# Macaron block (FFN, attention, FFN) on 8 cores: s spread by a product, centred weights in two halves, fewer filler products, the middle weights on GpSimd, and new orders

## The chip, the cores and the metric

One Trainium2 chip, all 8 cores, one launch. Core 2b+h has the queries of half h of batch entry b; the cores exchange nothing. The metric is the device time of the slowest core in microseconds. Engine names are those of the profile: PE is TensorE's matmuls, PEld its weight loads, DVE is VectorE, ACT is ScalarE, POOL is GpSimd, SP is SyncE.

## The reference

x has shape (4, 1024, 128). With LN(x) = (x - mean) / sqrt(var + 1e-5) over the last axis, three blocks follow each other:

```python
x = x + 0.5 * ffn(LN(x), k0, k1, k2, s0, s1, s2)
x = x + attn(LN(x), Wq, bq, Wk, bk, Wv, bv, Wo, bo)
x = x + 0.5 * ffn(LN(x), k0, k1, k2, s0, s1, s2)
# ffn: w(k) = where(k, 1, -1)
h = concatenate([x, -x]);  h = s0 * (h @ w(k0));  h = 2 * relu(h)
h = s1 * (h @ w(k1));  h = 2 * relu(h);  h = s2 * (h @ w(k2))
# attn: qk = q k^T, theta = 0.5 + 0.2 sigmoid(qk) + 0.15 tanh(qk) + 0.1 relu(qk)
# out = softmax(theta) v, then the output projection Wo, bo
```

The hidden widths are 512 and 512. The scales s0, s1, s2 are inputs, so their signs are not known ahead.

## The kernel before, in words

A core holds 8 tiles of 128 tokens: tiles 0 to 3 are its own (its queries), tiles 4 to 7 the other half of the batch entry (keys and values only). The work goes in units of two tiles: units 0 to 3 in the first FFN and in the attention's keys and values, units 4 and 5 (tiles 0 to 3 again) in the second FFN. In the code `g` is a unit, `p` half of the hidden channels, `j` a tile, `h` a half of the keys.

The mean and the scale of the layer norm are taken out of the FFN: `w0` is the first weight matrix with its columns centred, made by one product over each half of k0 (`centred_weights`, L982, two matmuls of 512 columns) and turned to SBUF by ScalarE with the sign of s0 as its scale (`first_weights`, L401). `w1` is made of k1 in four parts t = 0 to 3 (`middle_weights`): parts 1 and 0 on VectorE (L627), parts 3 and 2 on GpSimd (L359). Both use the columns of `sign_2n`. Every large product is split in a high and a low part (`HI`, `LO`): ScalarE writes the high part of an activation (`x_high`, L413; `hidden`, L417), VectorE the rest (`x_low`, L653; `hidden`, L657), and TensorE multiplies both.

Start of the kernel. `s_col` is loaded from the 3 scales as a broadcast to 128 partitions by ScalarE's queue (L399), behind k0 (L398). VectorE waits for it and makes `ge0`, `sign_w0`, two columns of `sign_2n`, and `sign` (L619 to L625, five operations). SyncE's queue has, in order, the first two pieces of x (L292, L293), k1 in two pieces (L294, L295), the second half of x (L296), the attention weights, b, k2, bo. TensorE first runs 40 filler products of zeros (`keep_warm(40, 7)`, L1079), then transposes unit 0, runs 6 fillers, the centring product, transposes unit 1, and waits for `first_weights_done`. Then come `layer_0(0, 1)`, 8 fillers, `layer_0(0, 0)`, and the dense part.

Each engine runs its own list in order, written out by hand: which unit's step comes next on TensorE, ScalarE, VectorE and GpSimd, with a semaphore for every kind of step. The orders at the top of the file (`X_TRANSPOSES`, `LAYER_0`, ..., `X2`) are only the positions that the waits count. PSUM has 8 banks, and tables beside the orders (`X_BANK`, `Z1_BANK`, ...) say which step uses which.

The stages in order of time: the start (to the first `layer_0`, L1001), the first FFN (`layer_1`, L1010, is its bulk; `layer_2`, L1020), keys, values and queries (L1045, L1049, L1054), scores (L1054), three VectorE passes for each pair of key half and tile (`relu_max` L709, `shift_add` L714, `add_full` L719), transposes of theta (L1068), exponentials (L455), products with the values (`attend`, L1073), the join of both halves (L724 to L740), and the second FFN, whose unit 5 goes by token in its last layer (`layer_2_by_token`, L1030) so that the end has no transpose. Two DMAs store the output.

Of the kernel before, what the change touches and what calls it, by code (L numbers as in the profile page):

```python
# [71 lines left out]
W0_BANK, WO_BANK, W_QUERY_BANK, W_VAL_BANK = 7, 6, 7, 1  # L72
X_BANK = (4, 3, 3, 0, 7, 1)
Z1_BANK = ((1, 5), (4, 6), (6, 1), (4, 0), (6, 0), (2, 0))
Z2_BANK = ((2, 7), (5, 3), (3, 1), (7, 0), (3, 7), (5, 1))
Y_BANK = (6, 4, 0, 4, 7, None)
Y_TILE_BANK = (2, 6)
FFN_T_BANK = (6, 2, 0, 2, 4, None)
KEY_BANK = (3, 6, 0, 3)
VALUE_BANK = (1, 5, 3, 0)  # L80
QUERY_BANK = (1, 4)
SCORE_BANK = ((2, 6, 0, 7), (6, 2, 1, 5))
THETA_BANK = ((2, 6, 1, 4), (6, 4, 7, 3))
ATT_BANK = ((0, 1, 7, 0), (6, 3, 5, 1))
# [7 lines left out]
def macaron_kernel(nc, x, w, b, bo, k0, k1, k2, s, out):  # L92
# [10 lines left out]
    BYTE = 2.0 ** 9  # L103
# [8 lines left out]
    with ExitStack() as ctx:  # L112
# [11 lines left out]
        b_col = sb("b_col", [P, 3, 1])  # L124
        s_col = sb("s_col", [P, 3])
# [15 lines left out]
        ge0 = sb("ge0", [P, 2])  # L141
        sign = sb("sign", [P, 2])
        sign_w0 = sb("sign_w0", [P, 1])
        sign_2n = sb("sign_2n", [P, 2])
# [37 lines left out]
        ge0_done = sem("ge0_done")  # L182
        signs_done = sem("signs_done")
        w0_ps = sem("w0_ps")
        first_weights_done = sem("first_weights_done")
# [28 lines left out]
        normalised = sem("normalised")  # L214
# [24 lines left out]
        x2_done = sem("x2_done")  # L239
        z2_ps = sem("z2_ps")  # L240
# [4 lines left out]
        middle_dve = sem("middle_dve")  # L245
# [25 lines left out]

        def key_ps(g):
            return bank[KEY_BANK[g]][:, 0:PAIR]

# [33 lines left out]
        def _(pool):  # L308
            def constants():
                nc.gpsimd.memset(centre[:, 0, :], -1.0 / D).then_inc(const_step, 1)  # L310
                nc.gpsimd.memset(centre[:, 1, :], 1.0 / D).then_inc(const_step, 1)
                pool.wait_ge(const_step, 2)
                nc.gpsimd.affine_select(out=centre[:, 0, :], in_=centre[:, 0, :], compare_op=ALU.not_equal,
                                        fill=1.0 - 1.0 / D, base=0, pattern=[[-1, P]], channel_multiplier=1)
                nc.gpsimd.affine_select(out=centre[:, 1, :], in_=centre[:, 1, :], compare_op=ALU.not_equal,
                                        fill=1.0 / D - 1.0, base=0, pattern=[[-1, P]],
                                        channel_multiplier=1).then_inc(centre_done, 1)
# [11 lines left out]
            def magnitudes():  # L329
                nc.gpsimd.tensor_tensor(mag[:, 0:2], s_col[:, 0:2], sign[:], ALU.mult).then_inc(mag_step, 1)  # L330
# [3 lines left out]
                nc.gpsimd.tensor_scalar(ffn_scale[:], mag[:, 2:3], s_col[:, 2:3], 2.0 * 2.0 * 2.0 * 0.5,  # L334
# [24 lines left out]
            def middle_weights(t):  # L359
                nc.gpsimd.tensor_scalar(w1[:, t, :, :], k1_u8[:, t, :].rearrange("p (m i) -> p i m", i=T2),  # L360
                                        sign_2n[:, 0:1], sign_2n[:, 1:2], ALU.mult,
                                        ALU.add).then_inc(middle_pool, 1)
# [6 lines left out]
            pool.wait_ge(signs_done, 1)  # L369
            magnitudes()  # L370
            pool.wait_ge(k1_in[1], 16)
            middle_weights(3)
            middle_weights(2)
            pool.wait_ge(k2_in, 16)
            last_weights()
            token_factor(0)
            pool.wait_ge(aggregates_done, nth(AGGREGATES, 3, 0))
            token_factor(3)
            pool.wait_ge(aggregates_done, nth(AGGREGATES, 1, 0))
            token_factor(1)  # L380
            pool.wait_ge(aggregates_done, nth(AGGREGATES, 2, 0))
            token_factor(2)
            pool.wait_ge(aggregates_done, nth(AGGREGATES, 1, 1))
            reciprocal_std(1)
            pool.wait_ge(aggregates_done, nth(AGGREGATES, 0, 1))
            reciprocal_std(0)
            pool.wait_ge(aggregates_done, nth(AGGREGATES, 3, 1))
            reciprocal_std(3)
            pool.wait_ge(aggregates_done, nth(AGGREGATES, 2, 1))
            reciprocal_std(2)  # L390
            pool.wait_ge(aggregates_done, nth(AGGREGATES, 5, 2))
            token_factor(5)
            pool.wait_ge(aggregates_done, nth(AGGREGATES, 4, 2))
            token_factor(4)

        @block.scalar
        def _(act):
            act.dma_start(k0_u8[:], k0.rearrange("(a p) f -> p a f", p=P)).then_inc(k0_in, 16)  # L398
            act.dma_start(s_col[:], s.rearrange("(a i) -> a i", a=1).to_broadcast([P, 3])).then_inc(s_in, 16)  # L399

            def first_weights():  # L401
                nc.scalar.activation(w0[:].rearrange("p t m -> p t m"),  # L402
                                     bank[W0_BANK][:].rearrange("p (m t) -> p t m", t=T1), ACT.Copy,
                                     scale=sign_w0[:, 0:1]).then_inc(first_weights_done, 1)
# [62 lines left out]
            act.wait_ge(signs_done, 1)  # L467
            act.wait_ge(w0_ps, 1)
            first_weights()
            act.wait_ge(x_ps, nth(X_TRANSPOSES, 1))  # L470
            x_high(1)
            act.wait_ge(z1_ps, nth(LAYER_0, 0, 1))
            h1_high(0, 1)
            act.wait_ge(z1_ps, nth(LAYER_0, 0, 0))
            h1_high(0, 0)
            act.wait_ge(x_ps, nth(X_TRANSPOSES, 2))
            x_high(2)
# [3 lines left out]
            h1_high(1, 1)  # L481
            act.wait_ge(z1_ps, nth(LAYER_0, 3, 1))
            h1_high(3, 1)
            act.wait_ge(z2_ps, nth(LAYER_1, 0, 1))
            h2_high(0, 1)
            act.wait_ge(z2_ps, nth(LAYER_1, 0, 0))
            h2_high(0, 0)
            h1_high(2, 0)
            act.wait_ge(z1_ps, nth(LAYER_0, 3, 0))
            h1_high(3, 0)  # L490
            act.wait_ge(z1_ps, nth(LAYER_0, 2, 1))
            h1_high(2, 1)
# [7 lines left out]
            ffn_out(1)  # L500
            act.wait_ge(z2_ps, nth(LAYER_1, 3, 1))
# [824 lines left out]
```

## Time and profile before

| | us |
|---|---|
| median of 3 runs | 74.77 (74.55 to 76.47) |
| the profiled execution | 74.76 |
| span of its slowest core, core 3 | 73.0 |
| spans of the other cores | 71.9 to 72.5 |
| time of the profiled execution outside that span | 1.76 |

In the profile's rows a group is one line of the code, one engine and one operation; a row of the timeline begins with its start in us from the start of the core's span, and with how long it took from the start of its first to the end of its last instruction. The idle time before it, and what ended that, stands in square brackets. Matmuls overlap each other, so a row of many matmuls is shorter than their number times the duration of one. "us to landing" is the time from the issue of a DMA until its data is there.

### The profile page before, as it was taken

How to read it: one execution, taken by the hardware profiler on the slowest of the kernel's cores; microseconds unless marked ns; L12 is line 12 of the kernel's file. 1: busy time of each engine (PE TensorE's matmuls, PEld its weight loads, DVE VectorE, ACT ScalarE, POOL GpSimd, SP SyncE). 2: the span in 40 equal slices, each digit the busy share in tenths (PEclk: the TensorE clock that was granted, in tenths of full speed). 3: DMA queues.
4: the chain of work that ended last, by engine and by line, in shares of the span. 5: the costliest groups of instructions: out<-in, count | busy, mean ns of one | idle time of the engine just before them, and what ended most of it. 6: DMA issues, size and time to landing. Idle time of an engine off the chain costs nothing.

```text
span 73.0 us, 1412 instructions; the slowest of 8 cores (71.9 to 73.0 us)
## 1 busy us (share of the span) xinstructions
PE 65.7 (90%) x529; PEld 61.4 (84%) x529; DVE 53.6 (74%) x163; ACT 37.8 (52%) x85; POOL 15.4 (21%) x45
## 2 busy tenths in 40 slices
PE   4994399999999999999997789999999989999960
PEld 4992399999999999998764579899998689999950
DVE  0033749999962197999999999999999997406460
ACT  0601567157613223896249999888865524333500
POOL 5300597057051004400440000000000000840000
PEclk9999999999999999999999999999999999999999
DMA  0706900000000000000000000000000000000003
GB/s 2 206 8 224 279 2 9 0 0 0 0 0 0 0 13 0 0 0 0 0 0 4 0 0 0 9 0 0 0 0 0 0 0 0 9 0 0 0 9 135
DMA packets 2390, 1.66 MB, mean 23 GB/s; under 512 B 464, under 2 KB 2256, under 8 KB 2384
## 3 DMA queue, kind: packets, MB, share of 16 engines
q1 hardware_dynamic: 1968, 1.44, 6.5%
q10 hardware_dynamic: 416, 0.13, 0.7%
q8 instruction: 4, 0.07, 0.3%
q14 instruction: 2, 0.02, 0.1%
HBM read 1.31 MB, written 0.26 MB: 22 GB/s over the span
## 4 chain that ended last, share of the span: by engine, by line
PE 66%; DVE 18%; DMA 8%; issue 2%; ACT 2%; ACTq 1%
PE bank L1010 31%; PE bank L1073 9%; DMA s_col<-s_dram 8%; PE bank L1001 8%; PE bank L1020 7%; DVE terms L709 5%; PE bank L1068 4%; DVE terms L714 3%; DVE terms L719 2%; PE bank L1040 2%; DVE x_sb L671 2%; PE bank L1054 1%; DVE xn L694 1%; PE bank L1030 1%; DVE h L660 1%
## 5 line engine op out<-in xcount | busy, mean ns | idle before, releaser
L1010 PE MATMUL bank<-h,w 128*128 128x256 f32 x192 | 25.1, 281 | 0.4 <-DVE h L660 0.4
L1010 PEld LDWEIGHTS bank<-h,w 128*128 128x128 f32 x192 | 23.5, 188 | 0.6 <-DVE h L660 0.6
L660 DVE SCALAR_TENSOR_TENSOR h<-bank,h 128x512 fp32r<-128x512 f32 x24 | 16.2, 686 | 8.4 <-ACT h L419 8.2
L419 ACT ACTIVATE h<-bank 128x512 fp32r<-128x512 f32 x24 | 13.7, 598 | 16.8 <-PE bank L1010 11.4
L1001 PE MATMUL bank<-xn_t,w 128*128 128x256 f32 x48 | 7.3, 286 | 2.1 <-ACT w L402 2.1
L1001 PEld LDWEIGHTS bank<-xn_t,w 128*128 128x128 f32 x48 | 6.2, 188 | 2.6 <-ACT w L402 2.3
L1073 PE MATMUL bank<-value,p_t 128*128 128x130 f32 x64 | 8.3, 277 | 0.0
L1073 PEld LDWEIGHTS bank<-value,p_t 128*128 128x128 f32 x64 | 7.8, 191 | 0.1
L341 POOL TENSOR_TENSOR token_scale<-mean_var,eps_mhalf 128x2 f32<-128x2 f32 x6 | 1.2, 196 | 30.3 <-DVE mean_var L689 30.1
L1054 PE MATMUL bank<-key_t,query_t 128*128 128x512 f32 x24 | 7.4, 422 | 0.1
L1020 PE MATMUL bank<-h,w 128*128 128x256 f32 x40 | 6.8, 288 | 0.0
L684 DVE BATCH_NORM_STATS2 stats<-x_sb 128x6 f32<-128x128 f32 x20 | 4.7, 280 | 2.7 <-DMA x_sb<-x_dram 2.6
L1079 PE MATMUL bank<-zeros 128*128 128x128 bf16 x54 | 5.3, 280 | 1.0 <-DVE zeros L616 1.0
L447 ACT ACTIVATE tanh_h<-bank 128x512 f32<-128x512 f32 x8 | 4.9, 633 | 1.8 <-DVE terms L709 1.8
L714 DVE SCALAR_TENSOR_TENSOR terms<-terms,row_max,tanh_h 128x512 f32<-128x512 f32 x8 | 5.8, 742 | 0.0
L1079 PEld LDWEIGHTS bank<-zeros 128*128 128x128 bf16 x54 | 4.9, 133 | 1.0 <-DVE zeros L616 1.0
L1020 PEld LDWEIGHTS bank<-h,w 128*128 128x128 f32 x40 | 5.4, 188 | 0.0
L1068 PE MATMUL bank<-ident,terms 128*128 128x128 f32 x32 | 4.6, 278 | 0.8 <-DVE terms L719 0.7
L455 ACT ACTIVATE p_t<-bank 128x512 f32<-128x512 f32 x8 | 4.6, 603 | 1.4 <-PE bank L1068 1.3
L719 DVE SCALAR_TENSOR_TENSOR terms<-tanh_f,terms 128x512 f32<-128x512 f32 x8 | 5.3, 680 | 0.0
L1068 PEld LDWEIGHTS bank<-ident,terms 128*128 128x128 f32 x32 | 3.6, 141 | 1.7 <-DVE terms L719 1.6
L451 ACT ACTIVATE tanh_f<-bank 128x512 f32<-128x512 f32 x8 | 4.9, 629 | 0.2 <-DVE terms L709 0.2
(83 smaller groups left out, 84.1 us busy)
## 6 DMA issues: line engine op xcount, KB each, us to landing
x_sb<-x_dram SPq DMA_DIRECT2D x2, 128.0 KB, 3.1
k_u<-k_dram SPq DMA_DIRECT2D x2, 128.0 KB, 5.8
x_sb<-x_dram SPq DMA_DIRECT2D x1, 256.0 KB, 6.0
w_raw<-w_dram SPq DMA_DIRECT2D x1, 256.0 KB, 6.3
out_dram<-x_sb SPq DMA_DIRECT2D x2, 128.0 KB, 1.7
k_u<-k_dram ACTq DMA_DIRECT2D x1, 128.0 KB, 3.1
k_u<-k_dram SPq DMA_DIRECT2D x1, 64.0 KB, 5.7
bo_wide<-bo_dram SPq DMA_DIRECT2D x1, 64.0 KB, 4.8
```

Of the source, the lines that this page charges most:

```text
L419: nc.scalar.activation(out_ap, z, ACT.Relu).then_inc(done, 1)
L447: nc.scalar.activation(tanh_h[:, place(h, j) % 4, :], score_ps(h, j), ACT.Tanh, scale=0.5).then_inc(tanh_half_done, 1)
L660: nc.vector.scalar_tensor_tensor(out_ap, z, 0.0, high.bitcast(F32), ALU.max, ALU.subtract).then_inc(done, 1)
L714: nc.vector.scalar_tensor_tensor(terms[:, h, j, :], terms[:, h, j, :], row_max[:, h, j:j + 1], tanh_h[:, place(h, j) % 4, :], ALU.subtract ...
L719: nc.vector.scalar_tensor_tensor(terms[:, h, j, :], tanh_f[:, place(h, j) % 4, :], K_TANH / (K_SIGMOID / 2), terms[:, h, j, :], ALU.mult, ...
L1001: last = nc.tensor.matmul(bank[Z1_BANK[g][p]][:, i * PAIR:(i + 1) * PAIR], w0[:, 2 * p + i, :], xn_t[:, slot(g), part, :], start=(part == ...
L1010: last = nc.tensor.matmul(z, w1[:, t, i, :], h1[:, slot(g), part, t, :], start=(part == HI and bool(at & START)), stop=(part == LO and boo ...
L1020: last = nc.tensor.matmul(bank[Y_BANK[g]][:, 0:PAIR], w2[:, t, :], h2[:, slot(g), part, t, :], start=(part == HI and bool(at & START)), st ...
L1054: last = nc.tensor.matmul(out_ap, lhs(a), rhs(c), start=(n == 0), stop=(n == 2))
L1068: last = nc.tensor.transpose(theta_ps(h, j)[:, cols], terms[:, h, j, cols], ident[:])
L1073: last = nc.tensor.matmul(att_ps(h, j), p_t[:, place(h, j) % 4, t * P:(t + 1) * P], value[:, h * NJ + t, :], start=(t == 0), stop=(t == NJ ...
L1079: nc.tensor.matmul(bank[b_][:, 0:P], zeros[:], zeros[:], start=True, stop=True)
```

## The change

1. s is loaded in one piece of three numbers to one partition by SyncE's queue, second after the first piece of x. TensorE spreads it to 128 partitions by a product with a row of ones (`spread_s`), and VectorE reads it from PSUM.
2. One VectorE operation gives `half_sign` (+0.5 or -0.5 for s0 and s1) in place of five; `keep_s` copies s to SBUF. The middle weights are (k - 0.5) * half_sign; the constant factors move into `centre` and into `ffn_scale`.
3. The centring product is done in two halves of the output tiles, each in a bank of its own, with a strided view of k0 as the moving operand; ScalarE turns the first half into `w0`, VectorE the second.
4. Fillers: 40, 6 and 8 become 17, 5 and 2.
5. All four parts of w1 are made on GpSimd, in the order 0, 1, 2, 3. The first piece of k1 goes to ScalarE's queue, in the place of s.
6. All orders and all bank tables are new. Each engine runs the same steps for the same units, apart from those above.

```diff
-            sp.dma_start(k1_u8[:, 0:2, :], k1_d[:, 0:2, :]).then_inc(k1_in[0], 16)
+            sp.dma_start(s_row[:], s.rearrange("(a i) -> a i", a=1)).then_inc(s_in, 16)
...
             act.dma_start(k0_u8[:], k0.rearrange("(a p) f -> p a f", p=P)).then_inc(k0_in, 16)
-            act.dma_start(s_col[:], s.rearrange("(a i) -> a i", a=1).to_broadcast([P, 3])).then_inc(s_in, 16)
+            act.dma_start(k1_u8[:, 0:2, :], k1_d[:, 0:2, :]).then_inc(k1_in[0], 16)
...
-            def signs_first():
-                nc.vector.tensor_scalar(ge0[:], s_col[:, 0:2], 0.0, 2.0, ALU.is_ge, ALU.mult).then_inc(ge0_done, 1)
-            def signs():
-                nc.vector.tensor_scalar(sign_w0[:], ge0[:, 0:1], BYTE, -BYTE, ALU.mult, ALU.add)
-                nc.vector.tensor_scalar(sign_2n[:, 0:1], ge0[:, 1:2], 2.0, -2.0, ALU.mult, ALU.add)
-                nc.vector.tensor_scalar(sign_2n[:, 1:2], ge0[:, 1:2], -1.0, 1.0, ALU.mult, ALU.add)
-                nc.vector.tensor_scalar(sign[:], ge0[:], -1.0, None, ALU.add).then_inc(signs_done, 1)
...
+            def half_signs():
+                nc.vector.tensor_scalar(half_sign[:], bank[S_BANK][:, 0:2], 0.0, 0.5, ALU.is_ge,
+                                        ALU.subtract).then_inc(half_signs_done, 1)
+            def keep_s():
+                nc.vector.tensor_copy(s_col[:], bank[S_BANK][:, 0:3]).then_inc(s_kept, 1)
+            def first_weights(i):
+                nc.vector.tensor_scalar(w0[:, 2 * i:2 * i + 2, :], w0_ps_ap(i), half_sign[:, 0:1], None,
+                                        ALU.mult).then_inc(first_weights_dve, 1)
...
+            def spread_s():
+                nc.tensor.matmul(bank[S_BANK][:, 0:3], ones_row[:], s_row[:], start=True, stop=True).then_inc(s_ps, 1)
-            def centred_weights():
+            def centred_weights(i):
                 for a in range(2):
-                    last = nc.tensor.matmul(bank[W0_BANK][:], centre[:, a, :], k0_u8[:, a, :].bitcast(FP8),
+                    last = nc.tensor.matmul(w0_ps_ap(i), centre[:, a, :],
+                                            k0_u8[:, a, :].bitcast(FP8).rearrange("p (m t) -> p t m", t=T1)[
+                                                :, 2 * i:2 * i + 2, :],
                                             start=(a == 0), stop=(a == 1))
```

The start of GpSimd's, VectorE's and TensorE's lists after the change:

```python
# GpSimd
wait(s_kept); magnitudes(); wait(k1_in[0]); middle_weights(0); middle_weights(1)
wait(k1_in[1]); middle_weights(2); middle_weights(3); wait(k2_in); last_weights()
# VectorE
zero_operand(); ones_row_fill(); wait(s_ps); half_signs(); keep_s(); statistics(0, 0)
wait(x_high 0); x_low(0); wait(w0_ps 2); first_weights(1); wait(x_high 1); x_low(1)
h1_low(0, 0); h1_low(0, 1); x_low(3); statistics(1, 0); h1_low(1, 0); ...
# TensorE
keep_warm(17, 7); wait(x_in[0]); transpose_pair(0); wait(s_in); spread_s()
wait(k0_in); centred_weights(0); centred_weights(1); keep_warm(5, 7)
wait(x_in[1]); wait(s_kept); transpose_pair(1)
wait(x_low 0, first_weights_act 1); layer_0(0, 0); wait(first_weights_dve 1); layer_0(0, 1)
keep_warm(2, 4); wait(x_low 1); layer_0(1, 0); layer_0(1, 1)
wait(h1_low (0, 0), middle_pool 1); layer_1(0, [(3, 0)]); wait(x_in[2]); transpose_pair(3)
layer_1(0, [(0, 0)]); transpose_pair(2); wait(middle_pool 2); layer_1(0, [(3, 1), (0, 1)])
wait(middle_pool 4, h1_low (0, 1)); layer_1(0, [(0, 3), ...])
```

In the attention, before, the last theta of tiles 2 and 3 come first and all 8 pairs are added before the first join; afterwards tiles 0 and 1 are joined (`join_halves`, `attention_out`) before `shift_add(1, 2)` and `add_full(1, 2)`, unit 4 goes first into the second FFN, and unit 5 second. Of VectorE's list around the scores, after the change:

```python
residual(2); key_low(1); statistics(2, 1); query_low(0); aggregate(2, 1); residual(3); query_low(1)
statistics(3, 1); relu_max(0, 0); normalise(2); aggregate(3, 1); relu_max(0, 3); relu_max(0, 1)
shift_add(0, 0); normalise(3); add_full(0, 0); key_low(2); ...
```

TensorE's list there is `scores(0, 0)`, `scores(0, 3)`, `scores(0, 1)`, `transpose_keys(2)`, `values(1, 0)`, `values(0, 1)`, `transpose_keys(3)` (which waits for `normalise(3)`), `values(2, 0)`, `scores(0, 2)`, and so on.

## Rows read from the trace of the kernel before

**Rows 1.** The cores: span, mean granted clock.

```profile
core 1: 72.5 us, clock 0.995
core 2: 72.4 us, clock 1.000
core 3: 73.0 us, clock 1.000
...
core 6: 71.9 us, clock 1.000
```

**Rows 2.** Chain that ended last, core 3: start, us, what.

```profile
1.22 5.88 DMA s_col<-s_dram
...
7.13 0.18 DVE ge L619
...
7.71 0.70 ACT w L402
...
8.46 0.73 PE bank L1001 x4
9.19 0.46 PE bank L1079 x8
...
30.45 0.71 PE bank L1010 x6
...
70.22 0.60 DVE x_sb L678 x2
```

**Rows 3.** Timeline of the start, core 2.

```profile
3.09 0.49 DVE L684 BATCH_NORM_STATS2 stats<-x_sb 128x6 f32<-128x128 f32 x2 [2.17 <-DMA x_sb<-x_dram]
...
5.22 0.63 PE L973 MATMUL bank<-ident,x_sb 128*128 128x128 f32 x2
...
5.89 0.38 ACT L414 ACTIVATE xn_t<-bank 128x256 fp32r<-128x256 f32 x1 [2.86 <-PE bank L973]
...
6.30 0.42 DVE L654 TENSOR_TENSOR xn_t<-bank,xn_t 128x256 fp32r<-128x256 f32 x1 [2.44 <-ACT xn_t L414]
...
6.64 0.16 DVE L619 TENSOR_SCALAR ge<-s_col 128x2 f32<-128x2 f32 x1
...
7.96 0.74 PE L1001 MATMUL bank<-xn_t,w 128*128 128x256 f32 x4 [0.88 <-ACT w L402]
```

**Rows 4.** Windows of PE, core 3: stretch, length, busy (matmuls), granted clock, DMA.

```profile
4.00:4.50 0.50, 0.50 (x8) 1.00 0.01 0
4.50:5.00 0.50, 0.50 (x10) 1.00 0.00 0
```

**Rows 5.** Timeline, core 1: the fillers and the centring product.

```profile
0.98 4.45 PE L1079 MATMUL bank<-zeros 128*128 128x128 bf16 x40 [0.98 <-DVE zeros L616]
...
6.29 0.96 PE L984 MATMUL bank<-k_u,centre 128*128 128x512 fp8e4 x2
```

**Rows 6.** DMA issues, core 3: KB each, median us from issue to landing.

```profile
x_sb<-x_dram SPq DMA_DIRECT2D x2, 128.0 KB, 3.1
k_u<-k_dram SPq DMA_DIRECT2D x2, 128.0 KB, 5.8
...
out_dram<-x_sb SPq DMA_DIRECT2D x2, 128.0 KB, 1.7
k_u<-k_dram ACTq DMA_DIRECT2D x1, 128.0 KB, 3.1
```

**Rows 7.** Groups by form: busy us, mean ns of one, idle before.

```profile
L660 DVE SCALAR_TENSOR_TENSOR h<-bank,h 128x512 fp32r<-128x512 f32 x24 | 16.2, 686 | 8.4 <-ACT h L419 8.2
...
L719 DVE SCALAR_TENSOR_TENSOR terms<-tanh_f,terms 128x512 f32<-128x512 f32 x8 | 5.3, 680 | 0.0
...
L360 POOL TENSOR_SCALAR w<-k_u,sign_2n 128x512 fp32r<-128x512 uint8 x2 | 1.5, 764 | 0.1
...
L628 DVE TENSOR_SCALAR w<-k_u,sign_2n 128x512 fp32r<-128x512 uint8 x2 | 1.1, 541 | 0.1
```

**Rows 8.** Windows of three stages, core 3: PE, PEld, DVE, ACT, POOL busy (instructions).

```profile
8.46:31.15 22.69, 22.69 (x198) 22.65 (x199) 17.26 (x51) 10.74 (x22) 9.04 (x20) 1.00 0.03 7
31.15:53.50 22.35, 21.13 (x149) 18.09 (x148) 22.24 (x62) 17.95 (x47) 1.78 (x4) 1.00 0.00 1
53.50:70.30 16.80, 16.32 (x135) 15.68 (x134) 11.28 (x39) 6.71 (x14) 2.33 (x6) 1.00 0.00 1
```

More of the change, by code:

```diff
@@ L846, in _ @@
             aggregate(2, 1)
-            dve.wait_ge(reciprocal_stds, nth(RECIPROCAL_STDS, 3))
-            normalise(3)
-            dve.wait_ge(scores_ps, nth(SCORES, 0, 2))
-            relu_max(0, 2)
+            dve.wait_ge(ffn_ps, nth(FFN_TRANSPOSES, 3))
+            residual(3)
+            dve.wait_ge(query_high_done, nth(QUERY_HIGH, 1))
+            query_low(1)
+            dve.wait_ge(residual_done, nth(RESIDUALS, 3))
+            statistics(3, 1)
             dve.wait_ge(scores_ps, nth(SCORES, 0, 0))
@@ L862, in _ @@
+            relu_max(0, 1)
+            dve.wait_ge(tanh_half_done, nth(TANH_HALF, 0, 0))
+            shift_add(0, 0)
+            dve.wait_ge(reciprocal_stds, nth(RECIPROCAL_STDS, 3))
+            normalise(3)
+            dve.wait_ge(shift_add_done, nth(SHIFT_ADD, 0, 0))
+            add_full(0, 0)
+            dve.wait_ge(key_high_done, nth(KEY_HIGH, 2))
+            key_low(2)
+            shift_add(0, 1)
+            dve.wait_ge(scores_ps, nth(SCORES, 0, 2))
+            relu_max(0, 2)
             dve.wait_ge(key_full_done, nth(KEY_FULL, 3))
@@ L863, in _ @@
             key_low(3)
-            dve.wait_ge(key_full_done, nth(KEY_FULL, 2))
-            key_low(2)
-            dve.wait_ge(scores_ps, nth(SCORES, 0, 1))
-            relu_max(0, 1)
-            dve.wait_ge(tanh_half_done, nth(TANH_HALF, 0, 3))
-            shift_add(0, 3)
-            dve.wait_ge(scores_ps, nth(SCORES, 1, 3))
-            relu_max(1, 3)
-            dve.wait_ge(tanh_full_done, nth(TANH_FULL, 0, 3))
-            dve.wait_ge(shift_add_done, nth(SHIFT_ADD, 0, 3))
-            add_full(0, 3)
@@ L904, in _ @@
-            maximum_step(2)
+            shift_add(0, 2)
+            maximum_step(0)
             dve.wait_ge(shift_add_done, nth(SHIFT_ADD, 1, 0))
@@ new lines, in _ @@
+            pe.wait_ge(h1_low_done, nth(H1_LOW, 1, 0))
+            layer_1(1, [(1, 0, START)])
+            layer_0(3, 0)
+            layer_1(0, [(2, 1)])
+            pe.wait_ge(h1_low_done, nth(H1_LOW, 1, 1))
+            layer_1(1, [(3, 1, START)])
+            layer_1(0, [(2, 0, STOP | DONE)])
+            layer_1(1, [(3, 0), (3, 3), (1, 2)])
+            pe.wait_ge(w_in, 16)
+            transpose_wo()
+            layer_1(0, [(1, 3, START)])
+            pe.wait_ge(x_low_done, nth(X_LOW, 2))
@@ L1133, in _ @@
[L1133 to L1143 removed]
+            layer_2(0, [(0, START)])
@@ new lines, in _ @@
+            layer_2(2, [(0, START)])
+            layer_1(3, [(2, 3), (2, 1, STOP | DONE)])
+            pe.wait_ge(h2_low_done, nth(H2_LOW, 2, 1))
+            layer_2(2, [(2,), (3,), (1, STOP | DONE)])
+            pe.wait_ge(normalised_dve, nth(NORMALISED_DVE, 1))
+            transpose_keys(1)
+            fold_value()
+            pe.wait_ge(w_query_low, 1)
+            queries(0)
+            pe.wait_ge(ffn_out_done, nth(FFN_OUT, 2))
+            transpose_ffn(2)
+            pe.wait_ge(h2_low_done, nth(H2_LOW, 3, 0))
@@ new lines, in _ @@
+            transpose_keys(2)
+            values(1, 0)
+            values(0, 1)
+            pe.wait_ge(normalised_dve, nth(NORMALISED_DVE, 3))
+            pe.wait_ge(value_done, nth(VALUE_OUT, 1))
+            transpose_keys(3)
+            pe.wait_ge(value_done, nth(VALUE_OUT, 0))
+            values(2, 0)
+            scores(0, 2)
+            values(2, 1)
+            pe.wait_ge(key_full_done, nth(KEY_FULL, 3))
+            pe.wait_ge(key_low_done, nth(KEY_LOW, 2))
+            values(3, 1)
@@ new lines, in _ @@
+            pe.wait_ge(x2_done, nth(X2, 2))
+            transpose_tile(5, 0)
+            layer_1(4, [(3, 1), (0, 2), (0, 1), (3, 3), (3, 0, STOP)])
+            pe.wait_ge(x_low_done, nth(X_LOW, 5))
+            layer_0(5, 0)
+            layer_1(4, [(0, 3, STOP | DONE)])
+            layer_0(5, 1)
+            layer_1(4, [(2, 3, START), (2, 2), (2, 0), (2, 1, STOP | DONE)])
+            pe.wait_ge(h1_low_done, nth(H1_LOW, 5, 0))
+            layer_1(5, [(0, 0, START), (3, 1, START), (0, 1)])
```

885 lines of the change are left out of this document (425 added, 460 removed).

## The prediction, made before the changed kernel ran

> **What bounds the kernel now.** I read the cores first, then the chain that ended last, then the start on other cores, then the windows of three stages. The cores end at 71.9 to 73.0 us [rows 1]. On the slowest, core 3, the chain begins with the load of s_col (5.88 us), goes over the sign operations and first_weights, and reaches layer_0 at 8.46 [rows 2]. From there it is almost all PE: 22.69 of 22.69 us busy until 31.15, where layer_1 of units 0 to 3 ends (30.45 + 0.71 [rows 2]); then DVE is the full one (22.24 of 22.35 us) until the last theta at 53.5, then PE again (16.32 of 16.80) [rows 8]. So nothing ahead of 8.46 is hidden: what the start loses, the end loses. The cores bear it out. Core 3 needs 73.0 - 8.46 = 64.5 us after its first layer_0, core 2 needs 72.4 - 7.96 = 64.4 [rows 1, 3].
>
> Why layer_0 starts at 8.46 or 7.96 differs. On core 2 s_col is no cause: its x had landed by 3.09, but the transposes start at 5.22, after the 40 fillers, x_high is at 5.89, x_low at 6.30, and the sign operations stand right behind it at 6.64 [rows 3]. There the fillers bound the start. On core 3 only, s came later still (7.1).
>
> A second thing is to be seen: the clock. The column of the granted clock reads 1.00 throughout, but the 40 fillers take 4.45 us on core 1 (111 ns each) [rows 5], and eight of the same kind later take 0.46 us (58 ns each) [rows 2]. These are TensorE's two levels, 1.2 and 2.4 GHz. On core 3 the count in half a microsecond rises at about 4.6 us, after 3.6 us of unbroken fillers [rows 4]; on core 1 the centring product at 6.29 still takes 0.96 us for two matmuls of 512 columns, so the rise came at about 7.0, after 6.0 us of PE work [rows 5]. Now this costs little, since it falls in fillers.
>
> **The start after the change.** I take x landing at 3.5 (3.09 on core 2 [rows 3]; the median is 3.1 us after an issue at 0.73, which gives 3.8 [rows 6]). 17 fillers at 0.11 us from 0.98 end at 2.9, so PE waits for x. The transposes take 0.63, and x_high follows 0.67 after their start [rows 3]: x_high 4.2 to 4.6. For s in one piece no row exists. From below it is 1.7 us (the output's DMA [rows 6]), from above 5.88 as s_col [rows 2], from an issue at 1.15: 2.9 to 7.0. I take the nearest rows, the x pieces of the same queue with 3.1 [rows 6]: 4.25. Then spread_s at 4.25, 0.35 for it and the semaphore, half_signs 0.16 (as L619 [rows 3]), keep_s 0.15, statistics 0.4, x_low 0.4: about 5.7. Beside it PE does the centring product at the low clock in 0.96 [rows 5], to 5.3, 5 fillers (0.55) and the transposes of unit 1 (0.2): 6.0. The second piece of x is now third in its queue (issue about 1.6, landing 4.7) and hidden by this. The conversion is split, 0.69 us on ACT becomes about 0.4 on each of ACT and DVE; DVE's half ends at 6.1, which only layer_0(0,1) needs. The strided view of k0 has no row; I take it at no cost, it is 0 to 1.0 us (the product again). So **layer_0 starts at 5.9**, between 5.3 (s at 3.6) and 8.8 (s at 7.0). That is 2.6 earlier than on core 3 and 2.1 earlier than on core 2.
>
> **What the clock takes back.** Before, 40 fillers led into an unbroken 3.6 to 6.0 us of work ahead of the rise. Now PE stops at 2.9, starts again at 3.5 to 3.9, waits again for s. No row shows the clock after such a start. My estimate puts the rise at the same distance, 3.6 to 6.0 us [rows 4, 5], behind the new start of unbroken work at about 4.3: 7.9 to 10.3, and to 11.9 behind layer_0 (5.9 + 6.0). From 5.9 on PE has work without a gap, and at 1.2 GHz it does half of it, so layer_0's start plus the loss is (5.9 + T) / 2 for a rise at T. The metric is the slowest of 8 cores, so I take T = 10.8 there: (5.9 + 10.8) / 2 = 8.35, against 8.46 before. Most of the front's gain is gone.
>
> The Trainium skill says the same from the other side (TensorE: Matmul & The Clock Gate, Part 1: The HAM clock gate): the default state is throttled, and activity releases it. By it fewer fillers only defer the cost from filler to work. The trace agrees as far as rows 4 and 5 show: low first, high after unbroken work.
>
> **The middle weights.** POOL starts magnitudes when s is kept (5.0), 1.1 us as now (7.76 to 8.86 on core 3), then 4 x 0.764 [rows 7]: 9.2, if k1's pieces have landed (5.8 after issue [rows 6]; the first piece, now second on ACT's queue, 7.0 at the latest, which would make it 10.1). PE needs part 3 after four halves of layer_0, two pairs of transposes and four steps of layer_1. At the high clock that is 5.9 + 3.5 = 9.4, at the low one 10.7 or later. Cost nothing, at worst 0.7. DVE loses 2 x 0.54 [rows 7] and 0.4 of sign operations; it was not full before 27, so nothing comes of it there.
>
> **The first FFN.** The same steps. 8 + 0 fillers there become 2: -0.35. Wo's transpose and the query fold now lie ahead of the end of layer_1, the transpose of one pair of keys behind: +0.1. I went through the new lists by hand to 18 us with the pitches of the timeline (0.235 for a step of layer_1, 0.6 for an ACT evacuation, 0.65 for a DVE one). PE finds its operands ready, with one stall of 0.1 where layer_0(3,1) waits for h2_low(0,1). I allow +0.2. Sum: -0.05.
>
> **Attention and second FFN.** Before, 31.15 to 73.0 is 41.85 us. By hand for the new order, from the end of layer_1 as zero: residual(2) on DVE at 2.1, scores(0,0) at 3.8, all DVE steps end to end from there. PE waits some 2.0 us for normalise(3), which stands behind three relu_max and a shift_add (PE free 7.2, keys at 9.2), and 0.65 for key_low(3). Tiles 0 and 1 are written at 23.5, the last theta (add_full(1,2)) at 24.9, against 22.35 now, because 2.4 us of joins stand ahead of it. layer_0(4) starts at 25.4, layer_1(4) at 27.5, and from there PE has 11.6 us of work without a gap: last product at 39.1, and as now 2.7 behind it for the residual and the store: 41.8, less 0.2 because I summed relu_max somewhat high. Against 41.85: -0.25. The pitches rest on L660 (686 ns) and L719 (680 ns) [rows 7], which start some 0.6 to 0.65 apart. From both sides I give this order -1.0 to +1.5.
>
> **The sum.** Effective start 8.35 - 8.46 = -0.1, first FFN -0.05, attention and end -0.25: -0.4 from this, and -0.2 because the core with late s is no longer a different core than the one with late x (the other cores sit 0.5 lower now). 73.0 - 0.6 = 72.4 of span, plus 1.76 outside: 74.2. The profiled execution (74.76) stands 0.01 under the median, so the numbers are of one scale. Rounded: **74.1**.
>
> **Rivals.**
> A. The clock rises as early as now (by 7 us on all cores), since the short pauses don't matter to it. For it: on core 2 and core 3 the rise comes long after fillers had begun, so pauses may be free. Against it: no core rose before 3.6 us of unbroken work. Then the effective start is (5.9 + 7.0) / 2 = 6.45: 2.0 less than 8.46. 73.0 - 2.0 - 0.3 = 70.7, and 72.5 in time. Here POOL's 9.2 is near, +0.1 to +0.7.
> B. The clock stays low well into layer_1, because new stalls (for s, for w1, for h2_low) break each run. Each us of delay costs 0.5. The point from which it is slower than before is (5.9 + T) / 2 = 8.9, T = 11.9; at T = 15 the effective start is 10.45, +2.0 on 8.46, less 0.3 and the 0.2: 74.5 of span, 76.3. For it: the list has more waits in the first 6 us. Against: at the low clock PE is the slow one, so the waits vanish.
> C. The one-piece s lands no earlier than s_col did (7.0). Then layer_0 starts at 8.8 and the clock costs up to 1 us more, 75.8. For it: s_col's size was 1.5 KB too, so size didn't set its 5.88. Against: it was the last of its queue.
> D. The attention's order idles more than my sum: the wait for normalise(3) pushes every later DVE step, +1.5: 75.6.
> The change does what it says in its edits; that fewer sign operations gain nothing by themselves (DVE waits for s anyway) is part of the sum.
>
> **How the numbers follow.** Chances: the forecast 0.45 (73.2 to 75.2), A 0.30, B 0.09, C 0.06, D 0.10. A measurement tells from no change about 2%, which is 73.3 to 76.3. Faster by more: A, and a tenth of the forecast: 0.34. Slower: half of B and C, a bit of D: 0.10. Within: 0.56. The range goes down to A's 72.3 and up to 75.7.
>
> **What would show it.** In the profile after: fillers end at 2.9, layer_0 at 5.3 to 6.3 on all cores; its four matmuls take 1.1 us rather than 0.73, and the halving of the pitch comes at 8 to 12 us; w1's part 3 at 9.2; layer_1 of units 0 to 3 ends between 30.2 and 31.4; from there 41 to 42.5 us; PE idle 2 us ahead of the third pair of key transposes. Matmuls of 0.73 at once in layer_0 would make A true, an end of layer_1 at 29 too. A first layer_0 after 7 makes the front wrong.

## The result, and the profile after

The changed kernel takes 77.87 us (median of 4 runs, 77.59 to 78.06) where the kernel before, beside it on the same chip, took 74.86 (4 runs). The ratio is 1.0395 [1.0351, 1.0439]: slower, against a forecast of 74.1 and a range of 72.3 to 75.7. The profiled execution took 77.85 us, 75.7 of them the span of core 5, so 2.15 lie outside it. Some executions of a kernel are a few per cent slower than its others (of the kernel before 76.47 against 74.55 to 74.96), and every ratio here leaves those out, so it need not be the quotient of the two medians beside it.

The cores come first, as in [rows 1].

```profile
core 1: 74.4 us, clock 1.000
...
core 4: 75.5 us, clock 0.976
core 5: 75.7 us, clock 0.977
...
core 7: 74.8 us, clock 0.998
```

Six cores end at 75.5 to 75.7 with a clock of 0.975 to 0.977, and two (1 and 7) a microsecond earlier with nearly full clock. Next the chain that ended last, core 5 (start, us, what), to be held beside [rows 2]:

```profile
0.73 2.76 DMA x_sb<-x_dram
3.53 0.69 PE bank L978 x2
4.22 0.53 PE bank L974 x2
...
6.02 7.98 POOL w L367 x4
14.05 2.18 PE bank L1017 x14
...
34.36 0.47 PE bank L1017 x4
...
58.26 0.67 DVE terms L721
...
73.24 0.35 DVE x_sb L680
```

s_col is gone from the chain; x is at its head. But four GpSimd operations, 7.98 us, now stand in it: the middle weights. Their group (busy us, mean ns of one, idle before) answers to the L360 row of [rows 7]:

```profile
L367 POOL TENSOR_SCALAR w<-k_u,half_sign 128x512 fp32r<-128x512 uint8 x4 | 8.0, 2005 | 0.1
```

Same engine, same shape, same types, 764 ns before and 2005 ns now. The timeline of PE on core 5 (idle time before it in brackets) shows what that does:

```profile
6.32 2.06 PE L1008 MATMUL bank<-xn_t,w 128*128 128x256 f32 x8
...
8.37 1.29 PE L1008 MATMUL bank<-xn_t,w 128*128 128x256 f32 x8
...
14.05 2.18 PE L1017 MATMUL bank<-h,w 128*128 128x256 f32 x14 [3.00 <-POOL w L367]
...
43.49 0.44 PE L1052 MATMUL bank<-ident,xn 128*128 128x128 f32 x2 [1.65 <-ACT value L449]
```

layer_0 starts 2.14 us earlier than on core 3 before, at half speed: its first eight matmuls take 2.06 us, where experiment 5 below has 1.19 (the column of the granted clock reads 1.00 here too, so the durations have to tell). Then PE idles for 3.00 us. Behind that idle time the clock falls, on six of the eight cores. Windows of PE on core 4 (pause 3.21), on core 5 (pause 3.00) and on core 1 (pause 2.50); columns: stretch, length, busy (matmuls), granted clock, DMA:

```profile
core 4: us, PE busy (x), PEclk, DMA share, GB/s
14.00:15.00 1.00, 1.00 (x6) 0.50 0.00 0
...
17.00:18.00 1.00, 1.00 (x9) 0.83 0.00 0
```

```profile
core 5: us, PE busy (x), PEclk, DMA share, GB/s
...
14.00:15.00 1.00, 0.95 (x8) 1.00 0.00 0
15.00:16.00 1.00, 1.00 (x9) 0.72 0.06 16
```

```profile
core 1: us, PE busy (x), PEclk, DMA share, GB/s
...
15.00:16.00 1.00, 1.00 (x11) 1.00 0.07 16
```

6 matmuls in a microsecond against 11: that is 1.2 against 2.4 GHz, for 3.4 us on each of the six cores. On core 5 the clock is still full when PE resumes, and falls only 1.4 us later. By stages (PE, PEld, DVE, ACT, POOL busy), beside [rows 8]:

```profile
6.32:34.84 28.52, 25.52 (x197) 25.12 (x196) 17.47 (x54) 11.24 (x24) 14.70 (x21) 0.94 0.06 18
34.84:58.93 24.09, 21.98 (x158) 19.36 (x157) 23.71 (x71) 18.38 (x45) 1.79 (x4) 1.00 0.00 1
58.93:73.20 14.27, 14.22 (x120) 13.94 (x120) 10.01 (x30) 6.08 (x13) 2.37 (x6) 1.00 0.01 1
```

| core 3 before, core 5 after | before | after | difference |
|---|---|---|---|
| span start to first layer_0 | 8.46 | 6.32 | -2.1 |
| first layer_0 to the end of layer_1, units 0 to 3 | 22.69 | 28.52 | +5.8 |
| from there to the end of the span | 41.85 | 40.86 | -1.0 |

In the middle row 3.0 us are idle time of PE (28.52 - 25.52), and the other 2.8 are PE busy longer with the same work, in two stretches at the low clock: in layer_0, and behind the pause. All of the loss is in that row.

### The profile page after: what moved, and what is told of

It is laid out like the page before. It is cut to its first block, busy times and chain, and to the rows that moved or that the text cites. A ratio compares the mean times of both kernels' runs of the same rounds, so it can differ in the third digit from the quotient of the medians.

```text
span 75.7 us, 1366 instructions; the slowest of 8 cores (74.4 to 75.7 us)
## 1 busy us (share of the span) xinstructions
PE 66.5 (88%) x503; PEld 62.3 (82%) x503; DVE 53.2 (70%) x160; ACT 37.8 (50%) x85; POOL 21.5 (28%) x47
## 4 chain that ended last, share of the span: by engine, by line
PE 62%; DVE 16%; POOL 11%; DMA 4%; issue 2%; ACT 1%; POOLq 0%
PE bank L1017 30%; POOL w L367 11%; PE bank L1027 6%; PE bank L1080 6%; PE bank L1008 5%; DMA x_sb<-x_dram 4%; DVE terms L716 3%; DVE terms L711 3%; PE bank L1061 3%; PE bank L1075 3%; DVE terms L721 2%; PE bank L1037 2%; PE bank L1047 2%; DVE xn L696 1%; PE bank L978 1%
## 5 line engine op out<-in xcount | busy, mean ns | idle before, releaser
L1017 PE MATMUL bank<-h,w 128*128 128x256 f32 x192 | 27.6, 291 | 3.0 <-POOL w L367 3.0
L1017 PEld LDWEIGHTS bank<-h,w 128*128 128x128 f32 x192 | 25.0, 197 | 3.4 <-POOL w L367 3.2
L1008 PE MATMUL bank<-xn_t,w 128*128 128x256 f32 x48 | 8.7, 323 | 0.0
L367 POOL TENSOR_SCALAR w<-k_u,half_sign 128x512 fp32r<-128x512 uint8 x4 | 8.0, 2005 | 0.1
L1008 PEld LDWEIGHTS bank<-xn_t,w 128*128 128x128 f32 x48 | 7.6, 228 | 0.0
L1027 PE MATMUL bank<-h,w 128*128 128x256 f32 x40 | 6.5, 285 | 0.0
L360 POOL TENSOR_TENSOR rstd<-mean_var,eps_mhalf 128x2 f32<-128x2 f32 x4 | 0.8, 195 | 18.3 <-DVE mean_var L691 18.3
L1061 PEld LDWEIGHTS bank<-key_t,query_t 128*128 128x128 f32 x24 | 4.1, 189 | 1.9 <-DVE query_t L707 0.5
L1027 PEld LDWEIGHTS bank<-h,w 128*128 128x128 f32 x40 | 5.3, 188 | 0.1
L420 ACT ACTIVATE xn_t<-bank 128x256 fp32r<-128x256 f32 x6 | 2.3, 384 | 5.4 <-PE bank L978 5.4
```

What stands on the lines that cost most here:

```text
L1008: last = nc.tensor.matmul(bank[Z1_BANK[g][p]][:, i * PAIR:(i + 1) * PAIR], w0[:, 2 * p + i, :], xn_t[:, slot(g), part, :], start=(part == ...
L1017: last = nc.tensor.matmul(z, w1[:, t, i, :], h1[:, slot(g), part, t, :], start=(part == HI and bool(at & START)), stop=(part == LO and boo ...
L1027: last = nc.tensor.matmul(bank[Y_BANK[g]][:, 0:PAIR], w2[:, t, :], h2[:, slot(g), part, t, :], start=(part == HI and bool(at & START)), st ...
L1061: last = nc.tensor.matmul(out_ap, lhs(a), rhs(c), start=(n == 0), stop=(n == 2))
```

## The experiments

Ten kernels ran, each with the kernel before beside it on its chip (medians 74.82 for 1 to 4, 74.86 for 5 to 8, 75.19 for 9 and 10). Edits 1 to 3 ask why the GpSimd operation is slow, 4 and 7 what the wait costs, 5, 6 and 8 what the clock takes at the start, 9 what s in one piece gives, and 10 prices the operation by itself.

**1. The form that the kernel before had.** One small operation is added, the column -0.5 * half_sign.

```diff
-    nc.gpsimd.tensor_scalar(w1[:, t, :, :], k1_u8[...], 0.5, half_sign[:, 1:2], ALU.subtract, ALU.mult)
+    nc.gpsimd.tensor_scalar(w1[:, t, :, :], k1_u8[...], half_sign[:, 1:2], offset[:, 0:1], ALU.mult, ALU.add)
```

> Change undone in one point: the four middle-weight operations on GpSimd are k * half_sign + offset (mult, add, both scalars as columns, the form of before), with one small GpSimd operation more that makes offset. Theory 1 (the pair subtract, mult is slow on GpSimd) and theory 2 (an immediate together with a column is slow) both expect 0.76 us for each of the four instead of 2.0, w1 ready at about 9.5 instead of 14.0, no wait of TensorE for it, and no stretch at the low clock behind it: a span of 71 to 71.7 us on all cores and a time of 73.0 to 73.6. Theory 3 (GpSimd is slowed by what runs beside it at that time, whatever the form) expects 2.0 us each and 77.9 us as now.

74.17 us (73.78 to 74.41), ratio 0.992 [0.9891, 0.9948]. The group, and PE's timeline on core 7 (72.0 us, one of the two slowest):

```profile
L368 POOL TENSOR_SCALAR w<-k_u,half_sign,offset 128x512 fp32r<-128x512 uint8 x4 | 3.0, 764 | 0.1
```

```profile
6.29 2.06 PE L1011 MATMUL bank<-xn_t,w 128*128 128x256 f32 x8
...
10.94 2.38 PE L1020 MATMUL bank<-h,w 128*128 128x256 f32 x18
```

764 ns again, eighteen matmuls of layer_1 in a row where the pause stood, every core at 0.994 or more. The time is 0.6 above the 73.6 expected at most: PE still has the low clock of the start (2.06 us). The whole loss hangs on the form of this operation.

**2. Is it the immediate 0.5?** A column that holds 0.5 in its place, subtract and mult kept.

```diff
-    ... 0.5, half_sign[:, 1:2], ALU.subtract, ALU.mult)
+    ... offset[:, 0:1], half_sign[:, 1:2], ALU.subtract, ALU.mult)
```

> As the changed kernel, (k - 0.5) * half_sign, but 0.5 comes from a column too instead of an immediate. Theory 1 (the pair subtract, mult) and theory 3 expect 2.0 us for each operation and 77.9 us; theory 2 (immediate together with a column) expects 0.76 us and 73.0 to 73.6.

78.62 us (one run). It is not the immediate:

```profile
L368 POOL TENSOR_SCALAR w<-k_u,offset,half_sign 128x512 fp32r<-128x512 uint8 x4 | 8.3, 2076 | 0.1
```

**3. Is it the subtraction or the order?** -0.5 added, then mult: the same value and the same order, with an immediate and a column as before. Only the first operation and the sign of its constant change.

```diff
-    ... 0.5, half_sign[:, 1:2], ALU.subtract, ALU.mult)
+    ... -0.5, half_sign[:, 1:2], ALU.add, ALU.mult)
```

> As the changed kernel, but (k + (-0.5)) * half_sign: add in place of subtract, immediate and column kept. If the subtraction itself is the slow part of theory 1: 0.76 us each and 73.0 to 73.6. If it is the order (the product last), or theory 2 or 3: 2.0 us each and 77.9.

73.84 us (one run), spans 70.2 to 71.6. It is the subtraction; the order is innocent:

```profile
L367 POOL TENSOR_SCALAR w<-k_u,half_sign 128x512 fp32r<-128x512 uint8 x4 | 2.7, 692 | 0.1
```

**4. What of the loss is the clock?** The changed kernel with 44 fillers in PE's pause; the slow operations and the wait for them stay.

```diff
             layer_1(0, [(3, 1), (0, 1)])
+            keep_warm(44, 1)
             pe.wait_ge(middle_pool, nth(MIDDLE_POOL, 3))
```

> As the changed kernel, with 44 filler products ahead of TensorE's wait for the last middle weights, so that the 3 us wait is spent busy; the wait itself stays. If the low clock from 15 to 18 us is a result of the idle wait: no granted clock under 0.99 on any core, all spans 74.4 to 74.8 as cores 1 and 7 of the changed kernel have them, and 76.5 to 77.0 us. If it has nothing to do with the wait: 75.6 and 77.9 as now.

76.63 us (76.55 to 76.79), ratio 1.0249 [1.0202, 1.0296]. Core 7, the slowest with 74.6, its timeline and one window of PE:

```profile
11.48 2.63 PE L1086 MATMUL bank<-zeros 128*128 128x128 bf16 x44
14.38 0.39 PE L1017 MATMUL bank<-h,w 128*128 128x256 f32 x1 [0.27 <-POOL w L367]
```

```profile
15.00:16.00 1.00, 1.00 (x10) 1.00 0.00 0
```

Work for nothing makes the kernel 1.2 us faster (77.87 to 76.63): that is the part of the low clock after the pause, which no core shows any more (all at 0.990 or more). What is left above experiment 1, 76.63 - 74.17 = 2.5 us, is the wait.

**5. What does the clock take at the start?** Experiment 3 with 24 opening fillers, and 3 more ahead of the wait for s, so that PE doesn't stop.

```diff
-            keep_warm(17, 7)
+            keep_warm(24, 7)
             pe.wait_ge(x_in[0], 16)
             transpose_pair(0)
+            keep_warm(3, 7)
             pe.wait_ge(s_in, 16)
```

> As e3 (add in place of subtract), with 24 opening fillers instead of 17 and 3 more behind the first transposes, so that TensorE has no pause of 0.6 us at 3 us. In e3 the first layer_0 starts at 5.9 to 6.5 us on all cores and its first eight matmuls take 2.06 us on most, at the low clock. If unbroken work ahead brings the rise forward, as before, these eight take 1.2 to 1.7 us on most cores, and the slowest core ends 0.5 to 1.2 us earlier than in e3: a span of 70.5 to 71.1 and 72.3 to 73.2 us. If the rise doesn't depend on the pause: as e3, 73.4 to 74.0.

72.7 us (72.2 to 73.79), ratio 0.9706 [0.9634, 0.9778], which beats both kernels. Core 0, the slowest with 70.3: timeline of PE, then the two stages.

```profile
0.98 2.74 PE L1086 MATMUL bank<-zeros 128*128 128x128 bf16 x24 [0.98 <-DVE zeros L618]
...
3.94 0.53 PE L1086 MATMUL bank<-zeros 128*128 128x128 bf16 x3
...
6.42 1.19 PE L1008 MATMUL bank<-xn_t,w 128*128 128x256 f32 x8
```

```profile
6.42:29.23 22.81, 22.81 (x197) 22.62 (x197) 16.98 (x54) 11.13 (x24) 9.64 (x21) 1.00 0.07 18
29.23:70.30 41.07, 36.37 (x279) 33.46 (x277) 34.07 (x100) 24.45 (x58) 4.17 (x10) 1.00 0.02 7
```

On all cores the first eight matmuls take 1.16 to 1.20 us, where experiment 3 has 1.61 on one core and 2.06 on seven. The first stage is 22.81 us, as good as the 22.69 of [rows 8]. Ten more fillers, and 1.1 us faster than experiment 3 (of which there is one run).

**6. More fillers still.** Experiment 3 with the 40 of the kernel before.

```diff
-            keep_warm(17, 7)
+            keep_warm(40, 7)
```

> As e3, with the 40 opening fillers of the kernel before. TensorE is then free for the transposes at 5.2 instead of 3.5, and layer_0 starts 1.0 to 1.4 us later, at 7.2 to 7.6, but at the high clock. If the low clock costs layer_0 and layer_1 what the forecast said (about 2.2 us on the slowest core), this is faster than e3 by 0.5 to 1.0 us: 72.7 to 73.3. If the low clock is cheap because waits hide it, it is slower than e3 by 1.0: 74.8.

73.42 us (73.31 to 73.51), ratio 0.9823 [0.9774, 0.9873]. Core 7 (71.4 us):

```profile
0.98 4.45 PE L1086 MATMUL bank<-zeros 128*128 128x128 bf16 x40 [0.98 <-DVE zeros L618]
...
7.56 1.16 PE L1008 MATMUL bank<-xn_t,w 128*128 128x256 f32 x8
```

The clock is up in layer_0, but layer_0 is 1.1 us later than in experiment 5; the time is 0.7 more. So fillers past those that cover the load of x cost time, and those that cover it pay.

**7. The slow form on two engines.** Subtract and mult kept, parts 0 and 1 on GpSimd, 2 and 3 on VectorE.

```diff
 # GpSimd
-            middle_weights(2); middle_weights(3)
 # VectorE
+            middle_weights(2); x_low(1); middle_weights(3)
```

> The changed kernel's form (k - 0.5) * half_sign kept, but parts 2 and 3 are made on VectorE, in its idle time at 6.5 and 7.5 us, and only 0 and 1 on GpSimd. If the slow subtraction is GpSimd's own: 0.54 to 0.6 us each on VectorE as mult and add had, 2.0 each on GpSimd, parts 0 and 1 ready at 8.0 and 10.0, no wait over 0.5 us, no low clock at 15, 73.4 to 74.2 us. If subtract with a uint8 operand is slow on both engines: over 1.5 us each on VectorE, and h1_low of unit 0 late by over 1 us, above 75.

73.79 us (73.45 to 75.61, 10 runs), ratio 0.9877 [0.9833, 0.9921]. The groups of GpSimd and of VectorE, and the latter's shortest, median and longest (ns):

```profile
L368 POOL TENSOR_SCALAR w<-k_u,half_sign 128x512 fp32r<-128x512 uint8 x2 | 4.2, 2083 | 0.1
```

```profile
L633 DVE TENSOR_SCALAR w<-k_u,half_sign 128x512 fp32r<-128x512 uint8 x2 | 1.3, 648 | 0.6 <-DMA k_u<-k_dram 0.6
```

```profile
L633 DVE TENSOR_SCALAR w<-k_u,half_sign x2: 486/648/810, 6.7 to 7.5; 128x512 fp32r<-128x512 uint8 x2
```

VectorE does the subtraction in 486 ns. The 648 is a mean with a second one that takes 810, and on core 7 the two take 486 and 654; GpSimd works beside both, and why the second is longer no run shows. With two slow operations less in the series, GpSimd's 2083 ns are hidden, so duration and place decide together.

**8. The kernel before with the new counts of fillers**, 17 and 2 in place of 40 and 8, and nothing else.

```diff
-            keep_warm(40, 7)
+            keep_warm(17, 7)
...
-            keep_warm(8, 7)
+            keep_warm(2, 7)
```

> The kernel before with 17 and 2 fillers instead of 40 and 8 (the 6 in the middle stay), nothing else. TensorE transposes at 3.5, but s_col lands at 4.7 to 7.1 on the eight cores and the five sign operations and the one full-width conversion still stand behind it. If late s sets the slowest core, layer_0 starts as late as now there (up to 8.4) and at the low clock: 75.0 to 76.5 us, not faster than before. If the fillers alone held the start back on every core: layer_0 at 6.5 and 73.5 to 74.3.

76.61 us (76.18 to 77.02), ratio 1.025 [1.0181, 1.032]. Core 0, the slowest with 75.2:

```profile
8.41 1.22 PE L1001 MATMUL bank<-xn_t,w 128*128 128x256 f32 x4 [2.15 <-ACT w L402]
...
9.63 2.91 PE L1001 MATMUL bank<-xn_t,w 128*128 128x256 f32 x12
```

layer_0 starts where it started before (8.41 against 8.46) behind s_col, PE idles 2.15 us ahead of it, and sixteen matmuls, from 8.41 to 12.54, run at about half speed. By itself, this edit of the change is a loss of 2.5%.

**9. Experiment 5 with s as a broadcast again.** The product is left out, s_col comes by ScalarE's queue as before, k1's first piece goes back to SyncE's.

```diff
-            sp.dma_start(s_row[:], s.rearrange("(a i) -> a i", a=1)).then_inc(s_in, 16)
-            act.dma_start(k1_u8[:, 0:2, :], k1_d[:, 0:2, :]).then_inc(k1_in[0], 16)
+            act.dma_start(s_col[:], s.rearrange("(a i) -> a i", a=1).to_broadcast([P, 3])).then_inc(s_in, 16)
```

> As e5 (add form, no pause in the fillers), but s is loaded as in the kernel before: a broadcast to 128 partitions, second on ScalarE's queue, with the first piece of k1 back on SyncE's queue; no spreading product. half_signs stands behind x_low(0). s_col landed at 4.7 to 7.1 us on the eight cores of the kernel before, against about 4 for the one-piece s. If the one-piece load is worth something: layer_0 starts at 6.0 to 8.0 depending on the core, 7.3 or more on the slowest against 6.4 in e5, and 73.5 to 74.8 us. If s is hidden behind x and the centring product either way: 72.2 to 73.0 as e5.

75.7 us (74.77 to 76.36, 10 runs), ratio 1.0035 [0.9981, 1.009]. That is 3.3 points above experiment 5, some 2.5 us, and more than the 73.5 to 74.8 expected. Core 1, the slowest with 73.7: its timeline and two windows of PE.

```profile
8.24 1.88 PE L1009 MATMUL bank<-xn_t,w 128*128 128x256 f32 x8 [2.31 <-ACT w L410]
```

```profile
9.00:10.00 1.00, 1.00 (x7) 0.50 0.51 135
10.00:11.00 1.00, 1.00 (x7) 0.50 0.00 0
```

s_col lands 6.11 us after its issue here, layer_0 waits 2.31 us for it, and the clock falls 0.2 us behind that wait. The gain of the load in one piece is thus a start that is earlier by up to 1.8 us, and a pause that isn't there to cost clock. The two queues changed with it, so how much of this is the single piece and how much its place in another queue is not told apart.

**10. The price list.** Experiment 5 with ten scratch operations on GpSimd, in the attention, where it has no other work; nothing uses their results.

```diff
+            probe(memset(probe_in, 1.0))
+            probe(tensor_scalar(probe_out, U8IN, 2.0, 0.5, ALU.mult, ALU.subtract))
+            probe(tensor_scalar(probe_out, U8IN, 2.0, 0.5, ALU.mult, ALU.add))
+            probe(tensor_scalar(probe_out, U8IN, 0.5, 2.0, ALU.subtract, ALU.mult))
+            probe(tensor_scalar(probe_out, U8IN, 0.5, 2.0, ALU.add, ALU.mult))
+            probe(tensor_scalar(probe_out, U8IN, 0.5, None, ALU.subtract))
+            probe(tensor_scalar(probe_out, F32IN, 0.5, 2.0, ALU.subtract, ALU.mult))
+            probe(tensor_scalar(probe_out, F32IN, 0.5, 2.0, ALU.add, ALU.mult))
+            probe(tensor_tensor(probe_out2, FLAT, FLAT, ALU.subtract))
+            probe(tensor_tensor(probe_out2, FLAT, FLAT, ALU.add))
```

> As e5, with ten operations of 128x512 on scratch tiles added on GpSimd in its idle time of the attention, to price the subtraction by itself (uint8 or float input; both scalars immediates; subtract in the first or the second place, or alone; and tensor_tensor). If any subtraction by a scalar is slow on GpSimd: about 2.0 us in all forms that have one, 0.6 to 0.8 in their twins with add. If it is uint8 with subtract: 2.0 for uint8 only. If only subtract ahead of mult: 2.0 for that one alone. The time stays near 72.7.

The groups of GpSimd; L414 is the first of the diff's tensor_scalar lines, L422 the last line:

```profile
L419 POOL TENSOR_SCALAR probe_out<-probe_in 128x512 fp32r<-128x512 f32 x1 | 2.5, 2533 | 0.1
L414 POOL TENSOR_SCALAR probe_out<-k_u 128x512 fp32r<-128x512 uint8 x1 | 1.9, 1947 | 0.1
L416 POOL TENSOR_SCALAR probe_out<-k_u 128x512 fp32r<-128x512 uint8 x1 | 1.9, 1940 | 0.1
L418 POOL TENSOR_SCALAR probe_out<-k_u 128x512 fp32r<-128x512 uint8 x1 | 1.8, 1811 | 0.1
L420 POOL TENSOR_SCALAR probe_out<-probe_in 128x512 fp32r<-128x512 f32 x1 | 1.1, 1108 | 0.1
L422 POOL TENSOR_TENSOR probe_out<-probe_in 128x512 f32<-128x512 f32 x1 | 1.0, 1043 | 0.1
L421 POOL TENSOR_TENSOR probe_out<-probe_in 128x512 f32<-128x512 f32 x1 | 1.0, 1041 | 0.1
...
L417 POOL TENSOR_SCALAR probe_out<-k_u 128x512 fp32r<-128x512 uint8 x1 | 0.6, 617 | 0.1
```

A subtraction of a scalar costs 1.8 to 2.5 us wherever it stands (first, second, alone) and whatever the input is (bytes or floats); the addition in its place costs 0.62 to 1.11 (mult and add on bytes, L415, 932 ns). A subtraction of two tensors costs what their addition costs.

The time was expected to stay near 72.7, and is 73.73 us (one run); the spans are 71.4 to 71.9 us against 69.1 to 70.3 in experiment 5. Beside the scratch operations some of VectorE's take longer: on core 6 one `max_step` of one column takes 1.05 us rather than 0.15, and one update of x_sb 0.99 rather than 0.35. VectorE is the full engine of this stage [rows 8], so GpSimd's work there was not free. How much of the difference comes from this is not shown.

## Why the prediction was wrong, point by point

**The step that failed: "4 x 0.764 [rows 7]"** in the middle weights, with its "Cost nothing, at worst 0.7". The row is of a mult and an add; the change issues a subtract and a mult. The prediction took the duration by engine, shape and type, and gave this term no bounds, though that pair of operations stood in no row on GpSimd. Measured: 4 x 2.005, w1 ready at 14.00 instead of 9.2, 3.00 us of idle time. Of the 3.7 us between the change and experiment 1, 2.5 are this wait and 1.2 the clock that falls in it (experiment 4). With the old form the kernel takes 74.17, 0.07 from the forecast, though part of that agreement is terms that cancel: the stages behind layer_1 take 41.06 us rather than the 41.6 forecast, and 2.17 lie outside the span rather than 1.76.

**The bound of the start: nearly right.** s left the chain, x heads it. layer_0 starts at 5.93 to 6.57, against 5.9 and a test of 5.3 to 6.3 that three cores miss. It is PE's own work at the low clock that is longer than summed: spread_s takes 0.58 rather than 0.35, and on core 5 PE has no gap from 3.53 to 6.32. For s in one piece 4.25 was taken between 2.9 and 7.0, and spread_s starts at 4.15. Rival C is out.

**What the clock takes back: right in kind, too large by 0.6.** The forecast said that fewer fillers defer the low clock into layer_0, at up to (10.8 - 5.9) / 2 = 2.4 us. On core 7 of experiment 1, from the first layer_0 to the end of layer_1 takes 24.65 us (30.94 - 6.29), where experiment 5 takes 22.81: the low clock costs 1.8. Start and loss together are 8.1, against 8.35. More fillers give back less than that, 1.1 (73.84 to 72.7, experiments 3 and 5). Experiment 8 shows it in the kernel before: 2.5%. Rival A (the clock is up by 7 us on all cores) is out: on cores 1, 5 and 7 the first eight matmuls take 2.06 us. On cores 3, 4 and 6 they take 1.49 to 1.65, so there the clock rose by 7.8 us, earlier than the forecast's 7.9 to 10.3. Rival A's 72.5 is what experiment 5 reaches, but with fillers that the change doesn't have.

**Rival B: half right.** Its result, a stall that keeps the clock low and a kernel that is slower, came about, and "new stalls (for s, for w1, for h2_low)" has w1 in it. But the argument against it, that at the low clock PE is the slow one and the waits vanish, rested on w1 at 9.2. By 14.00 PE had long been fast again, and idle.

**The first FFN: right.** In experiment 5, where neither clock nor wait disturbs, the stage takes 22.81 us against 22.69 (forecast -0.05).

**Attention and second FFN: right in sign and shape, too small.** Forecast 41.6 against 41.85 before. Measured 40.86 (changed kernel), 41.06 (experiment 1, core 7: 72.0 - 30.94), 41.07 (experiment 5): a gain of 0.8 to 1.0, inside the bounds of -1.0 to +1.5. The wait for normalise(3) was to free PE at 7.2 and give the keys at 9.2 after the end of layer_1; PE pauses 1.65 us and starts the transposes at 8.65 (43.49 - 34.84). The last theta ends at 24.1 rather than 24.9, the last product at 38.4 rather than 39.1 (73.2 - 34.84). So the sum was 0.8 us too long. It is no chance of one core: from the end of layer_1 to the end of the span the eight cores of the kernel before take 41.7 to 41.9 us, and those of the changed kernel and of experiments 1 and 3 to 6 take 40.8 to 41.3. Rival D is out. No run has the new order alone; that the order gives this 0.8 to 1.0 is read from the stage, where the change has little else.

**"-0.2 because the core with late s is no longer a different core": nothing bears it out.** The spans of experiment 5 lie 1.2 us apart, those before 1.1 [rows 1].

**The time outside the span** was taken as 1.76 and was 2.15, which is +0.4 of the miss.

In sum, experiment 5 against the kernel before: start 8.46 to 6.42, -2.0; first FFN +0.1; the rest -0.8; together -2.7, which is 73.0 to 70.3.

## What to carry to other kernels

A duration is a duration of one operation pair: when a change rewrites an expression that is mathematically the same, take the price by engine, shape, type and arithmetic operations, and where that pair has no row, bound it wide. In this kernel, a constant that GpSimd subtracts should be added with its sign turned. An operation that is off the critical path keeps its cover only as long as its duration holds, so give every "hidden" its distance in time. And filler work belongs where TensorE would idle ahead of its real work, no longer than that: 24 and 3 were worth 1.1 us over 17, while 40 gave 0.7 of it back.

## What the runs showed of the hardware that was not expected

GpSimd's subtraction of a scalar takes 2.1 to 3.1 times the addition's duration: 1940 against 617 ns and 2533 against 1108 in the price list, 1947 against 932 with mult first (2.1), 1811 ns alone. VectorE shows no such step: its subtraction took 486 ns where it was shortest (experiment 7), its mult and add 541 [rows 7]. The Trainium skill (GPSIMD Engine Reference, 4.1 Engine selection) has VectorE about twice as fast as GpSimd for two inputs, while one-input operations are roughly at line rate. The trace agrees roughly for mult and add (764 ns against VectorE's 541 in the same form [rows 7]); for the subtraction it doesn't, since 2005 ns is 4.1 times VectorE's 486 and more than GpSimd needs for two full inputs (1041), and the measurement decides. Why it is so no run shows.

TensorE's clock falls about a pause of a few microseconds, and not always in it. In the changed kernel it fell near the end of the pause on cores 3, 4 and 6 (at 13.8 to 13.9 us), but 0.6, 0.9 and 1.4 us after work had gone on at full clock on cores 0, 2 and 5. Nor does the length of the pause decide alone: the cores with pauses of 3.00 to 3.22 us fell to 0.50 and those with 2.50 and 2.67 didn't, nor did 2.68 and 2.90 in experiment 2; in experiment 9 cores fell with 2.31, 2.06 and 1.72. The Trainium skill (TensorE: Matmul & The Clock Gate, Part 1: The HAM clock gate) has the throttled state as the default that activity releases, and the drop after a pause, with the return once work has gone on for a while, agrees with that. What else decides beside the pause stays open.
